# Graph attention layer: target scores read back per tile, targets compared beside the gather, messages in four parts per visit

## The edit

Every tile of `relation_tables` reads its target scores back as soon as its store has landed, into the space of two inputs that are not used later; the one load goes. `split_exactly` and the comparisons of targets (`run_ends`, new) stand in the gather's shared stage between the mixing layer and `score_edges`, and `run_maxima` finds the gaps and their two reductions ready. Its way back no longer copies through GpSimd: TensorE reads the scanned tile. `edge_weights` goes: VectorE subtracts at the start of `weighted_messages`, and ScalarE takes the exponential of each part straight into the message tile. A visit's 17 columns come in four parts (4, 4, 4, 5): one load (whole rows of 265 numbers), one exponential and copy of the targets, single one-hots, one multiply, and one signal to each next engine. VectorE starts the next block's visits before it divides the last block. The start of a window's key span is clamped so that its group's rounds stay within the edges.

```diff
 # the key spans (prepared with the inputs)
+link(nc.vector.tensor_scalar(c.scr[0:1, 1, 0:nw], c.scr[0:1, 2, 0:nw], -float(span),
+                             float(NC - 1 + span), ALU.mult, ALU.add))
+starts = c.scr[0:1, 0, 0:nw * DEEP].rearrange("p (q k) -> p q k", k=DEEP)
+link(nc.vector.tensor_tensor(starts, starts, c.scr[0:1, 1, 0:nw].rearrange("p (q o) -> p q o", o=1)
+                             .to_broadcast([1, nw, DEEP]), ALU.min))
+link(nc.vector.tensor_copy(b[0:1, 0, :], c.scr[0:1, 0, 0:nw * DEEP]))
 # relation_tables, SyncE
-def step(t, b):
+def back(t):
+    sp.wait_ge(stored[t % 2], 32 + 32 * (t // 2 + 1))
+    sp.dma_start(wide[:, t * per:(t + 1) * per, :],
+                 dst_rows[t * P:(t + 1) * P, :].rearrange("n (r h) -> (n r) h", h=HD)
+                 .rearrange("(w p) h -> p w h", p=P)).then_inc(near_in, 16)
+for t in range(NT):
     sp.wait_ge(read_v, (t + 2) * (nb + 1 - half))
-    sp.dma_start(table[ds(t * P, P), :, :], out[:, b, :, :]).then_inc(stored[b], 16)
-    sp.dma_start(dst_rows[ds(t * P, P), :], near[:, b, :]).then_inc(stored[b], 16)
-tiles(sp, NT, step)
+    sp.dma_start(table[t * P:(t + 1) * P, :, :], out[:, t % 2, :, :]).then_inc(stored[t % 2], 16)
+    sp.dma_start(dst_rows[t * P:(t + 1) * P, :], near[:, t % 2, :]).then_inc(stored[t % 2], 16)
+    if t:
+        back(t - 1)
+back(NT - 1)
 # build_program
-load(g, "near", [(wide[:, k::2, :], dst_rows...[:, k::2, :]) for k in range(2)])
-split_exactly(g, "near", near, wide)
...
         add_into(g, "addmix", c.x, h)
+    split_exactly(g, "near", near, wide)
+    run_ends(g, "ends", c, targets, far, most)
     score_edges(g, "sco", c, keys, near, src_ready, weights)
...
-run_maxima(g, "runs", c, scores, targets, greatest)
+run_maxima(g, "runs", c, scores, far, most, greatest)
...
-edge_weights(g, "ew", scores, greatest)
-weighted_messages(g, "msg", c, staged, weights, c.x)
+weighted_messages(g, "msg", c, staged, weights, greatest, c.x)
 # run_ends, new: ScalarE issues 16 loads of targets; VectorE, moved from run_maxima
+link(nc.vector.tensor_tensor(far, t[:, 0:length + 1], t[:, 1:length + 2], ALU.is_gt))
+link(nc.vector.scalar_tensor_tensor(out=far, in0=t[:, 1:length + 2], scalar=0.0, in1=far,
+                                    op0=ALU.is_ge, op1=ALU.mult))
+nc.vector.tensor_reduce(above, far, AX, ALU.max).then_inc(above_in, 1)
+v.wait_ge(above_in, 1)
+link(nc.vector.tensor_tensor(far, t[:, 0:length + 1], t[:, 1:length + 2], ALU.not_equal))
+link(nc.vector.tensor_scalar(far, far, -BIG, None, ALU.mult))
+for k in range(2):
+    link(nc.vector.tensor_reduce(most[:, k:k + 1], far[:, k:k + length], AX, ALU.min))
...
 # run_maxima, GpSimd: the copies on the way back go; TensorE
-flip(back_st, back, back_t)
+pe.wait_ge(scanned, 1)
+for i in range(ns):
+    pe.wait_ge(back, i + 1)
+    for j in range(per):
+        at = (i * per + j) * P
+        mm = nc.tensor.transpose(pt[:, i % 2, j * P:(j + 1) * P], s[:, at:at + P], c.ident)
+    mm.then_inc(back_t, 1)
 # weighted_messages: parts = [(0, 4), (4, 8), (8, 12), (12, 17)]; SyncE, a part
-sp.dma_start(row[:, j, :], staged[:, ds(at + j, 1), 0:D].rearrange("p c d -> p (c d)")).then_inc(landed[j], 16)
+sp.wait_ge(weighed, (off + i) * np_ + q + 1)
+sp.dma_start(row[:, lo:hi, :], staged[:, ds(at + lo, hi - lo), :]).then_inc(landed[q], 16)
 # ScalarE, a part
-nc.scalar.copy(msg[:, j, D:D + HD], weights[:, ds(at + j, 1), :].rearrange("p a h -> p (a h)")).then_inc(shares, 1)
+act.wait_ge(used, (off + i) * np_ + q + 1)
+nc.scalar.activation(msg[:, lo:hi, D:D + HD], scores[:, ds(at + lo, hi - lo), :], ACT.Exp)
+nc.scalar.copy(to[:, lo:hi], c.dst[:, ds(at + lo, hi - lo)]).then_inc(shares, 1)
 # VectorE, a visit
-for j in range(MSPAN):
-    v.wait_ge(used, n * MSPAN + j + 1)
-    nc.vector.tensor_scalar(oh[:, j, :], c.nodes[:, ds(b * P, P)], c.dst[:, ds(at + j, 1)], None, ALU.is_equal)
-    v.wait_ge(landed[j], n * 16)
-    nc.vector.tensor_tensor(msg[:, j, 0:D]..., row[:, j, :]..., w..., ALU.mult).then_inc(weighed, 1)
+for q, (lo, hi) in enumerate(parts):
+    v.wait_ge(shares, n * np_ + q + 1)
+    for j in range(lo, hi):
+        nc.vector.tensor_scalar(oh[:, j, :], mine[:, k, :], to[:, j:j + 1], None, ALU.is_equal)
+    v.wait_ge(landed[q], n * 16)
+    nc.vector.tensor_tensor(msg[:, lo:hi, 0:D]..., row[:, lo:hi, 0:D]...,
+                            msg[:, lo:hi, D:D + HD]..., ALU.mult).then_inc(weighed, 1)
 # VectorE, the blocks
-tiles(v, NT, block_of)
+visits(0, 0, 1)
+with v.Fori(0, NT // 2) as i:
+    for k in range(2):
+        visits(i * 2 + k + 1, 1 - k, i * 8 + 4 * k + 2)
+        result(i * 2 + k, k, i * 8 + 4 * k + 2)
+result(NT - 1, 0, (NT - 1) * 4 + 1)
 # TensorE, a visit
-for j in range(MSPAN):
-    pe.wait_ge(shares, (off + i) * MSPAN + j + 1)
-    pe.wait_ge(weighed, (off + i) * MSPAN + MSPAN + j + 1)
-    nc.tensor.matmul(acc[:, k, 0:D + HD], oh[:, j, :], msg[:, j, :], ...).then_inc(used, 1)
+for q, (lo, hi) in enumerate(parts):
+    pe.wait_ge(weighed, (off + i) * np_ + np_ + q + 1)
+    for j in range(lo, hi):
+        mm = nc.tensor.matmul(acc[:, k, 0:D + HD], oh[:, j, :], msg[:, j, :], ...)
+    mm.then_inc(used, 1)
```

More of the change, by code:

```diff
@@ L372, in load_bounds, with load_spans @@
     return first, end, off
-def load_spans(eng, table, w):
+def load_spans(eng, table, w, starts=True):
     span, _, b = table
     most = -(-NC // span)
-    first = eng.value_load(b[0:1, 0, ds(w, 1)]).with_bounds(min_val=0, max_val=NC - 1)
+    if starts:
+        first = eng.value_load(b[0:1, 0, ds(w, 1)]).with_bounds(min_val=0, max_val=NC - 1)
     trips = eng.value_load(b[0:1, 1, ds(w, 1)]).with_bounds(min_val=1, max_val=most)
     off = count_of(eng, b[0:1, 2, ds(w, 1)]).with_bounds(min_val=1, max_val=b.shape[2] * most)
-    return first, trips, off
+    return (first, trips, off) if starts else (trips, off)
 def load_locked(eng, table, q, starts=True):
@@ L1624, in _, with relation_tables @@
                 v.wait_ge(read, 2 * KT)
-def relation_tables(g, name, c, xn, wt, table, dst_rows):
+def relation_tables(g, name, c, xn, wt, table, dst_rows, wide):
     nc = g.nc
@@ L1642, in relation_tables @@
         stored = [g.sem(f"{name}_stored{b}") for b in range(2)]
+        near_in = g.sem(f"{name}_near_in")
+        per = P // WIN
         half = nb // 2
@@ L1747, in split_exactly @@
         link_s = g.sem(f"{name}_chain")
-        with nc.Block() as block:
+        with g.block() as block:
             @block.vector
@@ L1950, in _, with run_ends, run_maxima @@
                                         ALU.mult).then_inc(final, 1)
-def run_maxima(g, name, c, scores, targets, out):
+def run_ends(g, name, c, targets, far, most):
+    nc = g.nc
+    length = NC // RUNS * P
+    with ExitStack() as ctx:
+        t = g.sb(ctx, f"{name}_targets", [P, length + 2], I16)
+        above = g.sb(ctx, f"{name}_above", [P, 1])
+        first = g.sb(ctx, f"{name}_first", [1, 1])
+        row = g.ps(ctx, f"{name}_row", [P, MMN])
+        loaded, link_s, above_in, row_out = (g.sem(f"{name}_{x}") for x in ("loaded", "chain", "above", "row"))
+        with g.block() as block:
+            @block.scalar
+            def _(act):
+                for r in range(RUNS):
+                    act.dma_start(t[r * HD:(r + 1) * HD, :],
+                                  targets[r * length:(r + 1) * length + 2].rearrange("(a n) -> a n", a=1)
+                                  .to_broadcast([HD, length + 2])).then_inc(loaded, 16)
+            @block.tensor
+            def _(pe):
+                pe.wait_ge(above_in, 1)
+                nc.tensor.transpose(row[0:1, 0:P], above, c.ident).then_inc(row_out, 1)
+            @block.vector
+            def _(v):
+                link = chain(v, link_s, 0)
+                v.wait_ge(loaded, 16 * RUNS)
+                link(nc.vector.tensor_tensor(far, t[:, 0:length + 1], t[:, 1:length + 2], ALU.is_gt))
[7 more added lines that the diff above has]
+                    link(nc.vector.tensor_reduce(most[:, k:k + 1], far[:, k:k + length], AX, ALU.min))
+                v.wait_ge(row_out, 1)
+                link(nc.vector.tensor_reduce(first, row[0:1, 0:P], AX, ALU.max))
+                link(nc.vector.tensor_copy(c.unsorted, first))
+def run_maxima(g, name, c, scores, far, most, out):
     nc = g.nc
@@ L1976, in run_maxima @@
         pe_col = g.ps(ctx, f"{name}_pcol", [P, MMN])
-        loaded = [g.sem(f"{name}_loaded{k}") for k in range(2)]
-        staged, turned, spread, link_s, ends_in, row_out, into_in, col_out, scanned, back_st, back_t, back = (
+        staged, turned, spread, link_s, ends_in, row_out, into_in, col_out, scanned, back_t, back = (
             g.sem(f"{name}_{x}") for x in ("staged", "turned", "spread", "chain", "ends", "row", "into",
-                                           "col", "scanned", "back_staged", "back_turned", "back"))
+                                           "col", "scanned", "back_turned", "back"))
         def by_run(x):
```

(86 more changed lines are left out.)

40 lines of the change are left out of this document (13 added, 27 removed).

## The program it belongs to

```python
h_all = jnp.einsum('nf,rof->rno', x, W).reshape(r, n, h, d)
h_src = h_all[edge_type, src]
h_dst = h_all[edge_type, dst]
scores = einsum('ehd,hd->eh', h_src, attn_src) + einsum('ehd,hd->eh', h_dst, attn_dst)
scores = jnp.where(scores > 0, scores, 0.2 * scores)
amax = jnp.maximum(segment_max(scores, dst), 0.0)
w = jnp.exp(scores - amax[dst])
w = w / (segment_sum(w, dst) + 1e-12)[dst]
out = segment_sum(h_src * w[..., None], dst)
```

## The kernel as it stood

| what | us |
|---|---|
| time, median of 3 runs | 5529.61 (5526.78 to 5537.58) |
| time of the profiled execution | 5526.61 |
| its span | 5524.7 |
| last gather of GpSimd to the end of `score_edges` | 3889 to 4337 |
| `run_maxima` | 4338.5 to 4467.2 |
| subtraction (VectorE), then exponential (ScalarE) of `edge_weights` | 6.69, then 5.43 |
| `weighted_messages`, first to last matmul | 4491 to 5040 |

### Its profile

The page is one execution under the profiler, slowest core; times in us unless marked ns, Lnnn a source line. Parts: engine busy times, 40 slices in busy tenths (PEclk is TensorE's granted clock), DMA queues, the critical chain, the costliest instruction groups (busy, mean ns, idle before and its releaser), DMA issues. The chain is left out here.

```text
span 5524.7 us, 66113 instructions
## 1 busy us (share of the span) xinstructions
PE 3086.0 (56%) x14014; PEld 2171.4 (39%) x14015; DVE 2063.5 (37%) x6251; ACT 720.7 (13%) x1828; POOL 1056.7 (19%) x1191
## 2 busy tenths in 40 slices
PE   0677779699673499929622001110111158886998
PEld 0344368588453377725300001110011036664555
DVE  6899810200435000021100140001343678886333
ACT  0111100100121122211100000000000022322222
POOL 1400000000100300030176777667000000000000
PEclk6899989899885699969855555555555579997999
DMA  2521144344100211223456545556322137774000
GB/s 74 206 80 77 65 117 130 93 122 130 33 0 1 93 61 46 76 87 122 119 197 196 194 140 185 191 192 205 113 95 92 39 98 201 201 200 110 12 11 23
DMA packets 487417, 611.31 MB, mean 111 GB/s; under 512 B 78538, under 2 KB 420699, under 8 KB 483643
## 3 DMA queue, kind: packets, MB, share of 16 engines
q1 hardware_dynamic: 372268, 408.37, 23.9%
q0 software_dynamic: 48608, 139.33, 8.6%
q10 hardware_dynamic: 66480, 62.95, 3.9%
HBM read 397.38 MB, written 213.10 MB: 111 GB/s over the span
## 5 line engine op out<-in xcount | busy, mean ns | idle before, releaser
L1846 POOL DMA_INDIRECT srcs_got<-relation_rows,table_row x784 | 799.8, 1020 | 391.7 <-issue 238.2
L2368 PE MATMUL msg_acc<-msg_msg,msg_oh 128*128 128x264 f32 x1666 | 451.8, 436 | 59.8 <-DVE msg_msg L2322 59.6
L478 PE MATMUL counts_acc<-onehot_lo,onehot_key 128*128 128x400 bf16 x1962 | 374.6, 348 | 145.8 <-DVE onehot_lo L460 145.8
L460 DVE TENSOR_SCALAR onehot_lo<-node_ids,source_lo 128x800 bf16<-128x800 int16 x981 | 415.5, 424 | 0.0
L2368 PEld LDWEIGHTS msg_acc<-msg_msg,msg_oh 128*128 128x128 f32 x1666 | 318.1, 208 | 185.4 <-DVE msg_msg L2322 139.3
L2322 DVE TENSOR_TENSOR msg_msg<-msg_row,scores 128x256 f32<-128x256 f32 x833 | 349.4, 419 | 2.3 <-DMA msg_row<-edge_rows 1.6
L1905 PE MATMUL sco_pg<-near_parts,sco_oh 128*128 x1280 | 76.9, 185 | 468.6 <-DVE sco_oh L1924 379.7
L478 PEld LDWEIGHTS counts_acc<-onehot_lo,onehot_key 128*128 128x128 bf16 x1962 | 191.0, 101 | 327.4 <-DVE onehot_lo L460 185.4
L651 PE MATMUL agg_agg<-x_gnn,agg_slab 128*128 128x257 f32 x1250 | 278.3, 382 | 40.7 <-DMA agg_slab<-edge_counts 40.7
L651 PE MATMUL agg_agg<-xn,agg_slab 128*128 128x257 f32 x1250 | 278.8, 382 | 23.0 <-DMA agg_slab<-edge_counts 23.0
L651 PEld LDWEIGHTS agg_agg<-x_gnn,agg_slab 128*128 128x128 f32 x1250 | 238.4, 191 | 76.8 <-DMA agg_slab<-edge_counts 41.1
(11 more groups left out here) (407 smaller groups left out, 4177.0 us busy)
## 6 DMA issues: line engine op xcount, KB each, us to landing
msg_row<-edge_rows SPq DMA_DIRECT2D x833, 128.0 KB, 2.3
edge_rows<-srcs_got SPq DMA_DIRECT2D x112, 927.5 KB
agg_slab<-edge_counts SPq DMA_DIRECT2D x50, 1600.0 KB, 8.2
sco_key<-target_keys ACTq DMA_DIRECT2D x256, 160.0 KB
edge_counts<-counts_out SPq DMA_DIRECT2D x100, 400.0 KB, 2.4
relation_rows<-tab_out SPq DMA_DIRECT2D x25, 1060.0 KB, 3.9
wide_w<-L_ffn_W ACTq DMA_DIRECT2D x14, 1024.0 KB, 6.5
srcs_got<-relation_rows,table_row POOLq DMA_INDIRECT x784
```

The lines of the kernel that those rows point to most:

```text
L460: ins = nc.vector.tensor_scalar(oh_lo[:, k, j, :], c.nodes[:, 0:LO], lo[:, ds(at + j, 1)], None, ALU.is_equal)
L478: mm = nc.tensor.matmul(acc[:, k, h, 0:HALF_LO], oh_key[:, k, j, :], oh_lo[:, k, j, h * HALF_LO:(h + 1) * HALF_LO], start=False, stop=Fals ...
L1846: nc.gpsimd.indirect_dma_start(got[:, b, j, :], None, rows_of, bass.IndirectOffsetOnAxis(ap=c.row[:, at:at + 1], axis=0)).then_inc(landed[ ...
L2368: nc.tensor.matmul(acc[:, k, 0:D + HD], oh[:, j, :], msg[:, j, :], start=False, stop=False, skip_group_check=True).then_inc(used, 1)
```

## On the chip

Faster: a run takes 2.2% less time than it did.

The changed kernel takes 5410.39 us (median of 8 runs, 5396.7 to 5421.02), against 5529.53 for the kernel before on the same chips (8 runs, 5525.4 to 5537.58). The ratio is 0.9781, with a 95% interval of 0.9768 to 0.9794: about 120 us faster. The forecast was 5392.

The account below looks back on a forecast made before the run. Three serial stretches of the first graph-attention layer were taken to decide, with VectorE bounding the messages. Savings of 80 (messages) + 45 (maxima) + 7 (exponential) + 7 (earlier gather), about 139 us, gave 5392 us, range 5340 to 5450.

Parts of the forecast that it names:

- the sign: Whole kernel: faster than before, chance 0.95; within 0.2% 0.01; slower 0.04.
- Merged multiplies: Messages, VectorE: multiplying four tiles at once saves about 0.04 us per tile, 35 us over 833 tiles.
- Block ends: Messages: next block's visits ahead of the result and two bound loads save about 1.8 us of each 4, 45 in all.
- Maxima and exponential: Maxima: 31 us scan wait and two 6.7 us reductions go, 45 in all; exponential no longer alone between barriers, 7.
- The step that failed: Before the score rounds: gather starts 22 us earlier, delayed rounds cost 15, so about 7 us gained.
- the target scores' read: Ahead of the gather: the 22 us read in one piece goes nearly whole, so the gather starts earlier.
- the delayed score rounds: After the mixing layer: some 45 us of VectorE work precedes the rounds, costing little more than two rounds, 15 us.
- The rival: Messages: ScalarE reloads a table at both switches in 196 parts, messages near 660, total 5575 us; slower had chance 0.04.

## Looking back

### Why the prediction was right on the messages and wrong on the gather's stretch

The forecast was 5392 us, 139 less than before, in a range of 5340 to 5450; 5410 was measured, 120 less, and the sign held. The main cause of the gain is the message stage: with the old messages alone put back, the kernel took 5519.9 us, 110 of the 120 us. The stage itself fell by 88 us, from 548.8 to 460.7; the old messages took 564.1 us when put back, 15 more than before the change, and the reason for these 15 was not found. That the total missed by only 18 us is in part luck: the messages brought 8 us more than forecast, the gather's stretch 31 less.

- **Merged multiplies: 35 us forecast, 43 measured.** The step was that four columns in one instruction save a fixed cost of about 0.04 us a column on VectorE. With single multiplies and all else as changed the stage took 504.1 us instead of 460.7, 0.05 a column for 833 columns. VectorE's busy time in the stage fell from 475.7 to 430.6 us.
- **Block ends: 45 us forecast, 43 net, but not for the whole reason given.** VectorE's idle time fell from 73 to 30 us. The forecast took the block ends of before and shortened them. It did not see that parts of four and five columns lengthen them first: with the division put back in front of the next block's visits, VectorE waited 86 us for the last matmuls of its blocks, where it had waited 22.5 before, and the stage took 549.5 us, as long as before the change. So parts without the new order would have been worth nothing: VectorE was busy for 43 us less there (432.9 for 475.7) and idle for as much more (116.7 for 73.1). The longer last burst of matmuls is one part of the wait. Another, by the trace, is the clock: with the division first, TensorE's granted clock was 0.50 to 0.53 in the first 2.5 us of every block and 0.88 over the stage, against 0.99 with the new order. The two parts were not separated. With the new order the wait is nil, and both gains stand.
- **Maxima and exponential: 45 + 7 forecast, 52 measured** from the last score matmul to the first message matmul. The scan begins as soon as the scores are staged, and the two reductions are gone. The two terms came out as about 47.7 and 4.5 (from the last copy of the maxima to the first message matmul it took 24.2 us before and 19.7 after), so the exact sum is chance.
- **The step that failed: the target scores' read brings 22 us and the delayed score rounds take 15, so 7 less.** The delay is the term that was mis-sized. From the last target scores that the table stage made (its last near score) to the last score matmul the kernel before took 1627 us. With the comparisons back in the maxima stage, and the scores still read per tile, it was 1610. In the changed kernel and three more traces with the same code up to there it was 1638 to 1660, on average 1651. So in the traces the earlier start brought 17 us of the 22, and the moved comparisons cost 28 to 50, on average 41, instead of 15. The times agree on the read: with it in one piece again the kernel took 5424 us, 14 more. Two things make the delay.

  The first is VectorE. The forecast counted 45 us of work on it, which was 51: the gaps are now fp32 instead of bf16, and a comparison takes 6.70 us instead of 3.43. And the forecast left out the wait for the targets' loads: it stood in the trace before, 22 us ahead of the first comparison, where the staging of the scores covered some 14 of it (4337 to 4352), and it moved along with the comparisons and became 28 us with nothing beside it on VectorE. So the first score one-hot came 90 us after the mixing layer's last addition instead of 12.

  The second is the gather, whose end the forecast took as not touched by this work. It ended 1203 to 1207 us after the last near score in the four traces, and 1175 without the comparisons in front of the rounds; the last section shows why. In the four traces where the rounds' own start was not the later limit, the last score matmul came 434.8 to 435.5 us after the gather's end: before the change, in the changed kernel's trace, without the moved comparisons, and with the read in one piece. In the other three it came 445 to 453 us after it. So in the changed kernel's trace the two limits fell together, and an earlier start of the rounds alone should have won little there; no run tried it.
- **So the moved comparisons were worth about 12 us, not the 30 of the forecast (45 less 15).** With them back in the maxima stage the kernel took 5422.3 us: 51 us longer maxima, and a stretch from the mixing layer to the last score matmul that was 31 us shorter than in the changed kernel's trace.
- **The profiled execution flatters the sum.** Its span, 5395, is near the forecast, since its mixing layer ended earlier than in two of the three other traces of the same code by 15 to 19 us after the tables. Over the four traces, the time from the tables to the last score matmul is on average 1651 us, against 1627 before: 24 us lost where 7 were expected to be won. With 88 and 52 won, that gives 116, near the measured 120. The end of the mixing layer itself is a poor guide here: the gather started 23 us earlier after the tables, and the mixing layer ended only 5 us earlier on average (1101 to 1120 us after the tables in the four traces, 1115 before).
- **The rival, two table loads in each of 196 parts, did not come.** One load stands in front of a visit's exponential, and VectorE waits for ScalarE only once in the stage, for 0.2 us. The groups of ScalarE in the message stage after the change:

```profile
L2325 ACT ACT_TABLE_LOAD x48 | 61.6, 1283 | 136.8 <-PE msg_acc L2395 136.8
L2325 ACT ACTIVATE msg_msg<-scores 128x32 f32 x192 | 44.0, 231 | 195.8 <-PE msg_acc L2395 195.1
L2326 ACT COPY msg_to<-dst_f 128x4 f32 x192 | 34.2, 178 | 0.0
```

48 loads stand in this stretch of 49 visits, and ScalarE itself waits for TensorE. (The forecast's price for this rival, messages near 660 us, gives by its own terms about 5582 us and not 5575.) No load stands between exponential and copy. That is in line with the Trainium skill, "ScalarE: Activation LUTs", section "Table sets: the hidden batching unit", which states that a copy is in every set.

### What to carry to other kernels

Coarser parts save fixed costs on the engine that paces a stage, and at the same time lengthen the burst that the last engine still has to do at each boundary; they pay when the boundary's wait is hidden, so price the two together. Work moved "beside" a long transfer is free only if nothing waits behind it: here it stood in front of the rounds that set the stage's end, and its own load, 22 us before and partly covered, took 28 us in the open, and it slowed the transfer itself. Read an earlier start upstream where the next stage really waits, here at the gather's end and not at the mixing layer's, which differed by 19 us between traces of the same code; take several traces before booking it.

### What the runs showed that was not expected

VectorE's long instructions held up the gather on GpSimd. An issue of the gather takes 0.95 us; beside the moved comparisons, GpSimd's timeline after the change shows these:

```profile
3835.29 0.95 POOL L1865 DMA_INDIRECT srcs_got<-relation_rows,table_row  x1 [0.31 <-issue]
3836.55 7.21 POOL L1865 DMA_INDIRECT srcs_got<-relation_rows,table_row  x1 [0.30 <-issue]
3844.07 6.42 POOL L1865 DMA_INDIRECT srcs_got<-relation_rows,table_row  x1 [0.30 <-issue]
3850.79 0.95 POOL L1865 DMA_INDIRECT srcs_got<-relation_rows,table_row  x1 [0.30 <-issue]
...
3857.30 9.41 POOL L1865 DMA_INDIRECT srcs_got<-relation_rows,table_row  x1 [0.30 <-issue]
3867.01 0.94 POOL L1865 DMA_INDIRECT srcs_got<-relation_rows,table_row  x1 [0.30 <-issue]
```

Set beside VectorE's rows of the same microseconds, the stretched issues end within 0.8 us of the two-input comparisons (3842.95, 3849.68) and, the last, of the scaling behind a comparison (3866.6); under the reductions, from 3849.7 and from 3866.6, issues take 0.95 us again. So the gather lost about 20 us (7.2 + 6.4 + 9.4 less 3 x 0.95). It lost 6 more in a wait for its own staging store while the targets were loaded (to 3834.0), and ended at 3896 instead of 3886, in spite of its start 24 us earlier. From its first issue to its last copy it took 1174.8 us, against 1146.4 without the comparisons in front of the rounds. The Trainium skill, "SBUF — State Buffer", section "Who interferes with whom", states that a VectorE instruction with two SBUF inputs contends with a GpSimd instruction that reads SBUF, and that a reduction never contends on this chip. This trace agrees with both, with 7.21 and 6.42 us against 0.95. Two inputs are not the only case here, though: the third issue lasted through the scaling, which reads one tile, and in three other traces an issue beside the scaling alone took 3.95 to 3.96 us. The rounds of this trace did not wait for the gather in the end, since their own start (3891.2) came as late: from the first to the last score matmul they took 439.6 us, and 439.3 to 439.5 in the three traces where they began after the gather's end.

The wait named "issue" ahead of one step of the mixing layer (the product of the output weights with the folded block) differs from trace to trace, 59.8 us before, 66.7 after, and 84.9 with single multiplies, though the code is the same up to that point in the last two. The runs of the changed kernel spread over 24 us, those of before over 12. What sets that wait was not tried.

TensorE's granted clock in the messages was 0.91 before, 0.99 after, and 0.88 with the division first, in whose block ends TensorE lay idle for about 4 us at a time. The blocks' starts make the difference. Before the change, TensorE was idle for 2.3 to 2.7 us at each of 24 block ends, and the first 5 us of matmuls behind 22 of them ran at a granted clock of 0.50 to 0.71. After the change it is idle for 0.6 to 1.6 us there; of the 20 starts behind more than 1 us, 18 ran at 1.00 and two at 0.66. The stage of the changed kernel runs almost all at 2.4 GHz.
